# Scores of head 2 between the two products with V, and VectorE's gated product behind u of head 2

**Trace summary.** How to read it: one execution, slowest core, us unless ns; L and a number is a source line. 1 busy time by engine, 2 the same in 40 slices (tenths; PEclk the granted TensorE clock), 3 DMA queues, 4 the chain that set the end, 5 groups by cost and what they waited for, 6 DMA issues and landing times. The chain is left out here.

```text
span 1730.3 us, 12901 instructions
## 1 busy us (share of the span) xinstructions
PE 1055.5 (61%) x3638; PEld 467.9 (27%) x3638; DVE 1332.9 (77%) x2234; ACT 1148.6 (66%) x876; POOL 479.6 (28%) x460
## 2 busy tenths in 40 slices
PE   2254455655655665565555555555506988979897
PEld 1010112222222222222222222223204454454544
DVE  5887779889988988988988987753584968869721
ACT  1498987998989889898898799994103323333331
POOL 3114214214114211411421401100362552624400
PEclk8555665666665676667666665566757989999999
DMA  1777986897888887798688778862000000000000
GB/s 41 171 171 154 188 170 146 172 176 160 170 168 160 181 162 166 164 190 158 147 187 171 164 160 165 177 139 74 0 0 0 1 0 13 0 1 13 0 13 13
DMA packets 107077, 194.96 MB, mean 113 GB/s; under 512 B 74080, under 2 KB 85088, under 8 KB 86496
## 3 DMA queue, kind: packets, MB, share of 16 engines
q0 software_dynamic: 18432, 134.23, 38.2%
q1 hardware_dynamic: 88544, 59.55, 15.9%
HBM read 40.39 MB, written 2.36 MB: 25 GB/s over the span
## 5 line engine op out<-in xcount | busy, mean ns | idle before, releaser
L1347 DVE SCALAR_TENSOR_TENSOR u<-scores,u 128x1024 f32<-128x1024 f32 x256 | 301.2, 1218 | 37.8 <-PE scores L442 35.0
L442 PE MATMUL scores<-op_qk 64*128 64x512 bf16 x512 | 204.4, 518 | 171.1 <-DVE u L1347 160.5
L1328 DVE TENSOR_SCALAR u<-recip_q_bc,recip_k 128x512 f32<-128x512 f32 x512 | 238.0, 527 | 42.9 <-DMA v<-u 36.7
L806 ACT ACTIVATE w<-w,curvature_sb 128x2048 f32<-128x2048 f32 x128 | 245.8, 1991 | 0.4
L800 ACT ACTIVATE w<-v 128x2048 f32<-128x2048 f32 x128 | 234.0, 1898 | 0.4
L675 PE MATMUL scores<-u,qk_rows 128*128 128x512 f32 x512 | 221.7, 595 | 0.0
L1068 POOL DMA_DIRECT2D v<-u x128 | 115.3, 930 | 353.7 <-ACT u L781 285.5
L454 PE MATMUL bc_pv<-w,v_group 128*9 128x512 f32 x1024 | 205.7, 665 | 1.2 <-ACT w L806 0.9
L1356 DVE SCALAR_TENSOR_TENSOR v<-u 128x2048 f32<-128x2048 f32 x64 | 161.4, 2525 | 0.0
L675 PEld LDWEIGHTS scores<-u,qk_rows 128*128 128x128 f32 x512 | 98.0, 192 | 124.2 <-issue 122.7
L779 ACT ACTIVATE v<-u 128x2048 f32<-128x2048 f32 x64 | 121.7, 1902 | 11.1 <-DVE u L1347 10.7
(11 more groups left out here) (268 smaller groups left out, 1904.4 us busy)
## 6 DMA issues: line engine op xcount, KB each, us to landing
v<-u POOLq DMA_DIRECT2D x128, 1024.0 KB, 9.0
recip_q_bc<-recip_q_rows SPq DMA_DIRECT2D x32, 1024.0 KB, 5.3
op_qk<-qk_rows SPq DMA_TRANSPOSE x128, 5.5
qk_rows<-in_h SPq DMA_DIRECT2D x2, 1024.0 KB
out_x<-x_res SPq DMA_DIRECT2D x8, 256.0 KB, 2.2
x_in<-in_x SPq DMA_DIRECT2D x24, 64.0 KB, 3.7
qk_rows<-in_w SPq DMA_DIRECT2D x3, 256.0 KB
u<-in_x SPq DMA_DIRECT2D x8, 64.0 KB, 2.0
```

Of the source, the lines that this page charges most:

```text
L442: ins = nc.tensor.matmul(SC[half][:, c, :], OP[64 * e:64 * e + 64, p, 1, kt * P:(kt + 1) * P], OP[64 * e:64 * e + 64, p, 0, :], start=True ...
L806: nc.scalar.activation(W[:, j, :], W[:, j, :], ACT.Exp, scale=NEGS2 if j in TWO_ROOTS else NEGS).then_inc(S["e_done"], 1)
L1328: ins = nc.vector.tensor_scalar(U[:, j, kt * SEQ:(kt + 1) * SEQ], RAS[:, j, :], rb, 1.0 / EPS, ALU.mult, ALU.min)
L1347: nc.vector.scalar_tensor_tensor(u, SC[half][:].rearrange("p a b -> p (a b)"), 0.0, u, ALU.max, ALU.mult).then_inc(S["u_done"], 1)
```

**Starting point.**

| | before |
|---|---|
| time, median of 3 runs | 1735.79 us (1735.1 to 1736.21) |
| the profiled execution's own time | 1732.07 us |
| its span | 1730.3 us |
| VectorE (DVE) busy | 1332.9 us (77%) |
| ScalarE (ACT) busy | 1148.6 us (66%) |
| TensorE (PE) busy | 1055.5 us (61%) |
| GpSimd (POOL) busy | 479.6 us (28%) |

**Reference program.**

```python
q, k, v = (hyperbolic_project(shape(x @ W.T + b)) for W, b in ...)
q = q * sigmoid(radial_weights)
dist2 = q_norm2 + k_norm2_t - 2.0 * qk
denom = max((1.0 - q_norm2) * (1.0 - k_norm2_t), EPS)
dist  = arccosh(max(1.0 + 2.0 * dist2 / denom, 1.0 + EPS)) / (sqrt_c + EPS)
attn  = softmax(-dist / sqrt(8))            # u = dist2 / denom
x = layernorm(x + (attn @ v) @ Wo.T + bo + x @ Wb.T + bb)
h = silu(x @ wg.T) * (x @ wu.T)             # the gated product, the product with up
x = layernorm(x + h @ wd.T)
```

**Patch.** TensorE does the scores of head 2 behind the first product with V and ahead of the second. VectorE does `finish_silu` (the gated product and the product with up) behind u of head 2, no longer ahead of r of head 2.

```diff
                 if has(-1):
                     weigh(i - 1, 0)
+                if has(1):
+                    scores(i + 1, 2)
+                if has(-1):
                     weigh(i - 1, 1)
                 if g == 3 and proj:
                     turn_x(i + 7, gated)
                 if has(1):
-                    scores(i + 1, 2)
                     scores(i + 1, 3)
...
                 if has(1):
                     front(1)
                     head_u(i + 1, 1)
-                if has(-6):
-                    finish_silu(i - 6)
                 if has(1):
                     front(2)
                     head_u(i + 1, 2)
+                if has(-6):
+                    finish_silu(i - 6)
```

**Effect.** The kernel now needs 0.60% more time.

The change made the kernel slower: 1745.92 us median (1739.78 to 1750.06, 9 runs) against 1735.10 us (1729.88 to 1738.58, 9 runs), a ratio of 1.0060 with a 95% interval of 1.0044 to 1.0075. The profiled execution took 1740.88 us with a span of 1739.1 us (1732.07 and 1730.3 before). VectorE's busy time is 1335.2 us, 2.3 more than before, ScalarE's 1149.0, 0.4 more, and TensorE's 1068.9, 13.4 more. What moved beside that are waits.

What follows compares the result with a forecast made beforehand. The prediction took ScalarE to set the layer-0 loop's pace, itself waiting for pair 0's end. It added about 5 us from eight iterations with g = 1, little gained elsewhere: 1736 + 5 = 1741 us, range 1724 to 1758.

Steps and rivals of the forecast that it cites:

- ScalarE sets the pace: Layer-0 loop: VectorE waits for ScalarE's variance roots at each iteration's head, 61.3 us in 24 iterations.
- VectorE's 28.1 us of waits for scores: Layer-0 loop: removing VectorE's wait for head 2's scores saves at most 28.1 us, about 1.2 an iteration; little expected back.
- What stands ahead of the end of pair 0 is untouched: ScalarE waits for pair 0's end; r and u of head 0 and scores of head 1 ahead of it stay unchanged.
- The overlap of the pairs is lost: Products with V: scores of about 1.0 us between the pairs end their half overlap; pair 1 ends 4.6 us or more behind.
- pair 1 takes 3.6 us by itself: Product with V of heads 2 and 3, once no longer overlapped with pair 0: 3.6 us.
- With g = 1 head 2's logarithm comes 2.6 us later by pair 1: Late u of head 1 delays the scores' second half; pair 1 ends near 682.5, wanted at 679.9; ScalarE waits 2.6 us.
- 0 to 2 us of it stay, 5 us in all: Eight g = 1 iterations: part hides in ScalarE's 8.4 us of waits for v; 0 to 2 us each stay, about 5.
- elsewhere nothing: Other iterations: pair 1's later end just suffices in most, 4.6 us against 5.0 behind pair 0; little is gained.
- Who waits: At the logarithm of head 2, ScalarE waits for the later pair 1, 2.6 us in iterations with g = 1.
- The sum: Whole kernel: 1736 us plus about 5 us staying in eight iterations with g = 1 gives 1741 us.

Runs made afterwards that it cites:

- TensorE's half alone: Against the kernel before, only the scores of head 2 go between the two pairs, gated product left ahead of r of head 2: 1744.56 us, ratio 1.0061.
- VectorE's half alone: Against the kernel before, gated product and product with up behind u of head 2, pairs side by side, g = 3 turn of x moved: 1737.91 us, ratio 1.0019.

**Why the prediction was right, and where a size was off.**

The main cause of the measured outcome, 0.60% more time: in iterations with g = 1 (g is the iteration's number modulo 4) VectorE does its projection to the ball ahead of r and u of head 1, so u of head 1 ends only after pair 0, the product with V of heads 0 and 1. The scores of head 2, now between the pairs, wait for it and hold pair 1, the product of heads 2 and 3, back behind them. Pair 1 ends late, and ScalarE's logarithm of head 2 or VectorE's copy of the sums waits for it. With the old order put back in just these iterations the kernel took 1736.56 us, ratio to the kernel before 1.0007 (0.9993 to 1.0021). With the projection moved behind u of head 1 in both kernels the changed one took 1742.90 us and the unchanged one 1743.82; that move costs 0.52% by itself.

- *ScalarE sets the pace, and VectorE's 28.1 us of waits for scores bring little.* Right. Between 300 and 1150 us these waits fell to 12.3 us, and VectorE's waits for ScalarE's roots, for the added roots to land and for pair 1 rose by 3.9, 6.8 and 6.3 us. TensorE's half alone took 1744.56 us, VectorE's half alone 1737.91 against 1734.24 before, so neither half gained.
- *What stands ahead of the end of pair 0 is untouched.* True of the instructions, but not of the time. With g = 1 ScalarE's waits for pair 0 were 26.1 us in the eight iterations, 17.9 before: TensorE was at 2.4 GHz throughout pair 0 in one of the eight, in four before. Why is open; when pair 1 multiplied a constant tile in place of the exponentials, in the changed order, it was five of the eight. Where pair 0 was slow, head 2's logarithm was mostly held no longer by that, as pair 1 could begin only behind u of head 1.
- *The overlap of the pairs is lost, and pair 1 takes 3.6 us by itself.* Right where TensorE stays at 2.4 GHz: 3.61 us. The Trainium skill, page "TensorEngine Tiling (Array Packing)", section "Key Properties", states that tiles work in parallel and that a change of the tiling mode drains TensorE; the trace agrees as far as it goes, for the pairs took 5.48 us as one piece before, and 3.61 us each with the scores between them when the clock was full.
- *With g = 1 head 2's logarithm comes 2.6 us later by pair 1, and 0 to 2 us of it stay, 5 us in all; elsewhere nothing.* The place, the mechanism and the 2.6 us came out: ScalarE began that logarithm 16.4 us behind its table load for the exponentials before and 18.9 us after, in the mean, 2.5 us later. What stays was put too low. All 8.4 us that ScalarE waited for v in the loop, in which a part can hide, lay in these eight iterations, so the prediction's own figures give 8 x 2.6 - 8.4 = 12.4 us and not 5. Measured are 1.34 us an iteration, 10.7 in eight. The others became shorter by 0.2 to 0.3 us each, 5.0 us in all, where the prediction had nothing.
- *The clock.* The prediction had none in it. In six of the eight iterations ScalarE's wait for pair 1 was 0.3 to 2.0 us, as pair 0 itself ended late; in one of these, pair 0 took 5.23 us, u of head 1 was nearly done when it ended, and the wait was 0.75 us. In a seventh, pair 0 was fast, TensorE idled 2.44 us, its clock fell, pair 1 took 6.21 us, and ScalarE waited 5.66 us.
- *Who waits.* The prediction named only ScalarE. When ScalarE no longer had to wait for pair 1 (which multiplied a constant tile), the kernel still took 1747.55 us, ratio to the kernel before 1.0070 (1.0047 to 1.0093), as VectorE's copy of the sums, ahead of r of head 3, waited up to 2.4 us for pair 1 and passed that on to v. This taker was the step that was missing; pair 1's late end counts, not one engine's wait for it.
- *The sum.* 1741 us was predicted and 1745.92 measured. In the profiled pair the loop of the first layer took 5.8 us more, near the 5 of the sum, but as a loss of 10.7 us less a gain of 5.0 that was not foreseen: that is luck. The medians of nine runs differ by 10.8. A part of the profiled difference, 3.4 us, lies in the second layer, where no instruction differs, and how much of it the medians hold is open.

What stays open: why VectorE's half alone costs 0.19% (0.06 to 0.33%), and why the projection's move alone costs 0.52%.

**What to carry to other kernels.**

An instruction that is moved up in an engine's list brings its own waits along, and they hold what stands behind it, here pair 1 behind up to 2.44 us of idle time: ask of each iteration, the odd ones too, whether the moved instruction's inputs are ready at the new place. Here three iterations in four were indifferent to the move and the fourth made the loss. And before a wait is taken away, list all takers of what is late: here freeing ScalarE only showed VectorE's copy of the sums.

**What the runs showed of the hardware that was not expected.**

TensorE's clock rises at different moments in iterations that look alike. Windows of the same iteration of the kernel before, and then of the one after, both with g = 1; in both TensorE had stood idle for 6 us (939 to 945 and 944 to 950) and then had the same work. The columns are busy time and count of PE, PEld (loads of weights), DVE, ACT and POOL, then the clock, the DMA share and GB/s:

```profile
947.00:949.00 2.00, 2.00 (x10) 2.00 (x11) 2.00 (x3) 2.00 (x2) 0.00 (x0) 0.50 1.15 238
949.00:951.00 2.00, 2.00 (x8) 0.86 (x7) 1.93 (x4) 2.00 (x2) 0.00 (x0) 0.55 1.02 213
951.00:953.00 2.00, 2.00 (x12) 0.49 (x12) 1.93 (x4) 2.00 (x3) 0.00 (x0) 1.00 0.94 197
```

```profile
952.00:954.00 2.00, 2.00 (x10) 2.00 (x11) 2.00 (x3) 2.00 (x2) 0.00 (x0) 0.50 1.09 225
954.00:956.00 2.00, 2.00 (x8) 0.92 (x7) 1.93 (x4) 2.00 (x2) 0.00 (x0) 0.50 1.10 229
956.00:958.00 2.00, 2.00 (x6) 0.26 (x6) 1.93 (x4) 2.00 (x3) 0.00 (x0) 0.50 0.96 201
958.00:960.00 2.00, 2.00 (x8) 0.38 (x6) 2.00 (x4) 0.46 (x2) 0.00 (x0) 0.54 0.99 205
```

The first is at 2.4 GHz (1.00) from 951, when the scores of head 1 end and pair 0 begins; the second is still at 1.2 GHz at 958, in the middle of pair 0. So pair 0 ends later there: ScalarE's wait for it was 1.48 us in the first and 3.41 in the second. The clock was full throughout pair 0 in four of the eight iterations with g = 1 before, and in one after.

The second layer, whose instructions are the same in both kernels, shows a difference of the clock too. From the last table load for the exponentials of the first layer's loop to the end it was 558.4 us in the profile before and 561.8 in the one after, and over 5 us at the same place of its last part, with TensorE busy throughout, the clock was 0.79 in the one (1628 to 1633) and 0.50 in the other (1634 to 1639). Of the 8.8 us between the two profiles 3.4 are of this kind. Six variants of the kernel, with the same second layer, had one profile each: two took 558.5 and 558.6 us there, among them the one with the whole change and a constant tile in pair 1, and four took 561.6 to 561.9, among them the one with VectorE's half of the change alone. Whether the longer time goes with the kernel or comes by chance, single profiles don't show.
